# A state-space block's skip term: the transposes of x for the second half of the tokens moved ahead of the dt products, and a table load moved ahead of a copy

## The diff under test

In half 1 alone, the turned tiles 0 and 1 come ahead of all products with W_dt, tile 2 behind product 1 and tile 3 behind product 2; product 0 and product 3 have none behind them. They go to banks 6 and 7 instead of 4 and 5. VectorE takes their products with D in the same order: tiles 0 and 1 ahead of the copy of c_t, tiles 2 and 3 behind dtx of d = 0 and 1. Ahead of the copy of half 1's rows ScalarE applies softplus to one column of `a_neg`, into a tile that nothing reads.

```diff
--- before.py
+++ after.py
@@ -109,7 +109,7 @@
 
 
     TH, QU = NT // NH, HALF // 2
-    FRONT, DBANKS, DOWN_BANKS = ((6, 7), (0, 1)), (4, 5), (2, 3)
+    FRONT, DBANKS, DOWN_BANKS = ((6, 7), (0, 1)), ((4, 5), (6, 7)), (2, 3)
 
     LN_BANKS = {1: FRONT, 2: FRONT, 3: ((0, 1), (6, 7))}
     X_BANK, XD_AT = 5, 58
@@ -284,6 +284,7 @@
         oT = [part(P_AT + P_RING * PER_CHUNK * P + NT * C + HALF * i, HALF) for i in range(1)]
         o_rec = recip[:, :, :].rearrange("p a i -> p (a i)").rearrange("p (i h) -> p i h", h=HG)
 
+        table = sb("table", [P, 2])
         yT = part(0, CT * T).rearrange("p (k t) -> p k t", k=CT)
 
 
@@ -889,6 +890,8 @@
                         xs_ready[h].step(A(xs[:, d - 1, cols], xs[:, d - 1, cols], ACT.Silu))
 
                 yield place(h, 69)
+                if h:
+                    A(table[:, 0:1], a_neg[:, 0:1], ACT.Softplus).then_inc(ev("table_set"), 1)
                 wait(xd_psum[h], 1)
                 x_rows_ready[h].step(A(x_rows[:, cols], PS[0:XR, X_BANK, :], ACT.Copy))
                 for d in range(DTL):
@@ -1238,7 +1241,7 @@
 
             def times_d(h, i):
                 wait(d_psum[h], i + 1)
-                d_read[h].step(V.tensor_tensor(y_s[:, h * TH + i], whole(DBANKS[i % 2]), d_all[:, :], ALU.mult))
+                d_read[h].step(V.tensor_tensor(y_s[:, h * TH + i], whole(DBANKS[h][i % 2]), d_all[:, :], ALU.mult))
 
             def steps(h):
                 cols = half_cols(h)
@@ -1282,6 +1285,10 @@
                         if j < TAPS - 1:
                             own_(ins)
                     conv_done[h].step(ins)
+                if h:
+                    yield place(h, 69)
+                    times_d(h, 0)
+                    times_d(h, 1)
                 yield place(h, 71)
                 wait(c_psum[h], 1)
                 c_ready[h].step(V.tensor_copy(c_t[:, half_tiles(h), :], PS[:, FRONT[h][1], 0:TH * 2 * S].rearrange(
@@ -1294,7 +1301,10 @@
 
                         wait(b_out[h], 1)
                     dtx_ready[h].step(V.tensor_tensor(dtx[:, d, cols], dt_t[:, d, cols], xs[:, d, cols], ALU.mult))
-                    times_d(h, d)
+                    if h == 0:
+                        times_d(h, d)
+                    elif d < TH - 2:
+                        times_d(h, 2 + d)
 
             def down_weights():
 
@@ -1609,7 +1619,7 @@
                     wait(d_read[h], i - 1)
                 at = (h * TH + i) * P
                 for d in range(DTL):
-                    last = tr(PS[:, DBANKS[i % 2], d * P:(d + 1) * P], xs[:, d, at:at + P], ident[:, :])
+                    last = tr(PS[:, DBANKS[h][i % 2], d * P:(d + 1) * P], xs[:, d, at:at + P], ident[:, :])
                 d_psum[h].step(last)
 
             def steps(h):
@@ -1685,6 +1695,11 @@
                         wait(d_read[0], TH)
                     last = mm(PS[0:XR, X_BANK, :], w_x[:, d, :], xs[:, d, cols], start=(d == 0), stop=(d == DTL - 1))
                 xd_psum[h].step(last)
+                if h:
+                    yield place(h, 68)
+                    wait(dt_ready[0], DTL)
+                    turn_x(h, 0)
+                    turn_x(h, 1)
                 for d in range(DTL):
                     yield place(h, 70 + 3 * d)
                     if d == 0:
@@ -1701,7 +1716,10 @@
                             last = tr(PS[:, FRONT[h][1], i * 2 * S:(i + 1) * 2 * S], x_rows[R:XR, at:at + P],
                                       ident[R:XR, R:XR])
                         c_psum[h].step(last)
-                    turn_x(h, d)
+                    if h == 0:
+                        turn_x(h, d)
+                    elif d and d < TH - 1:
+                        turn_x(h, 1 + d)
 
             def gate_of_x(i):
```

## What the kernel has to compute

```python
xz = x @ W_in.T
xr, z = jnp.split(xz, 2, axis=-1)
xc = conv(xr, conv_w) + conv_b                      # four taps along the tokens
xs = silu(xc)                                       # 512 channels
dt_r, b_sel, c_sel = jnp.split(xs @ W_x.T, [64, 80], axis=-1)
dt = softplus(dt_r @ W_dt.T + b_dt)
def step(h, inp):
    a_bar = jnp.exp(dt_t[:, :, None] * a_diag)
    h = a_bar * h + (dt_t * x_t)[:, :, None] * b_t[:, None, :]
    y = jnp.einsum('bds,bs->bd', h, c_t) + D * x_t
    return (h, y)
return y * silu(z) @ W_out.T
```

## Baseline

| | us |
|---|---|
| time, median of 3 runs (lowest to highest) | 619.73 (614.09 to 622.24) |
| span of the profiled execution, slowest core | 614.5 |
| spans of its 8 cores | 606.4 to 614.5 |
| mean granted TensorE clock of die 0 / die 1 | 0.927 / 0.929 |
| busy in the span: TensorE | 504.1 (82%) |
| VectorE | 427.4 (70%) |
| ScalarE | 286.4 (47%) |
| GpSimd | 296.7 (48%) |

### One profiled run, no edit

How to read it: one execution, slowest core, us unless ns; L and a number is a source line. 1 busy time by engine, 2 the same in 40 slices (tenths; PEclk the granted TensorE clock), 3 DMA queues, 4 the chain that set the end, 5 groups by cost and what they waited for, 6 DMA issues and landing times.

```text
span 614.5 us, 9389 instructions; the slowest of 8 cores (606.4 to 614.5 us)
## 1 busy us (share of the span) xinstructions
PE 504.1 (82%) x3736; PEld 328.4 (53%) x3736; DVE 427.4 (70%) x701; ACT 286.4 (47%) x363; POOL 296.7 (48%) x212
## 2 busy tenths in 40 slices
PE   2999798999899998979989576556666665889997
PEld 2857665555557775654434254344444444575486
DVE  4267397989796235578576899999999999363011
ACT  1223023344336767645543655665566655445300
POOL 1000414999994001001004799999999998203000
PEclk9989599999899999998995858999888888899999
DMA  8964775200000000000001110010110000000001
GB/s 219 231 221 137 227 193 168 61 4 1 4 1 4 2 2 3 1 2 0 3 0 50 54 70 35 35 69 34 35 68 35 35 35 0 1 2 0 0 22 47
DMA packets 19889, 32.45 MB, mean 53 GB/s; under 512 B 4259, under 2 KB 12963, under 8 KB 19843
## 3 DMA queue, kind: packets, MB, share of 16 engines
q1 hardware_dynamic: 18614, 30.73, 16.9%
q10 hardware_dynamic: 1232, 1.12, 0.5%
HBM read 24.25 MB, written 1.21 MB: 41 GB/s over the span
## 4 chain that ended last, share of the span: by engine, by line
PE 52%; DVE 29%; issue 11%; ACT 3%; DMA 3%; SPq 2%; DVEq 0%; ACTq 0%
DVE arena L1344 8%; DVE arena L1332 6%; DVE slots L1180 6%; PE PS L1592 5%; PE PS L1548 5%; PE PS L1849 4%; PE PS L1839 4%; PE PS L1561 4%; PE PS L1455 3%; PE PS L1799 3%; PE PS L1405 3%; PE PS L1824 2%; DVE cos L1344 2%; PE PS L1777 2%; DMA arena<-in_WqT 2%
## 5 line engine op out<-in xcount | busy, mean ns | idle before, releaser
L752 POOL TENSOR_TENSOR arena<-arena 128x1024 f32<-128x1024 f32 x64 | 149.8, 2369 | 53.9 <-DMA arena<-b_d 48.3
L1799 PE MATMUL PS<-ident,arena 128*128 128x128 f32 x448 | 78.8, 308 | 67.1 <-DVE arena L1332 58.1
L1344 DVE TENSOR_TENSOR_SCAN arena<-PS,arena 128x1024 f32<-128x1024 f32 x56 | 127.1, 2276 | 3.1 <-ACT PS L958 3.1
L1799 PEld LDWEIGHTS PS<-ident,arena 128*128 128x128 f32 x448 | 58.3, 158 | 104.4 <-DVE arena L1332 44.8
L931 ACT ACTIVATE arena<-PS 128x1024 f32<-128x1024 f32 x72 | 73.6, 1024 | 71.0 <-PE PS L1561 54.3
L1180 DVE TENSOR_REDUCE slots<-PS 128x1 f32<-128x512 f32 (+3 forms) x152 | 93.0, 657 | 19.4 <-PE PS L1551 17.6
L958 ACT ACTIVATE PS<-arena,a_neg 128x1024 f32<-128x1024 f32 x64 | 71.4, 1115 | 8.9 <-DVE arena L1344 7.5
L1548 PE MATMUL PS<-arena 96*128 96x512 bf16 (+3 forms) x192 | 58.9, 344 | 7.8 <-DMA arena<-arena 2.9
L1561 PE MATMUL PS<-arena 99*128 99x128 bf16 x576 | 55.9, 221 | 0.0
L1592 PE MATMUL PS<-arena 128*32 128x128 f32 x1152 | 51.7, 282 | 0.0
L1332 DVE SCALAR_TENSOR_TENSOR arena<-PS,c_t,arena 128x512 f32<-128x512 f32 x64 | 46.4, 725 | 3.8 <-PE PS L1799 3.8
(11 more groups left out here) (228 smaller groups left out, 924.3 us busy)
## 6 DMA issues: line engine op xcount, KB each, us to landing
arena<-b_d SPq DMA_DIRECT2D x16, 512.0 KB, 3.3
arena<-arena SPq DMA_DIRECT2D x22, 192.0 KB
arena<-arena SPq DMA_DIRECT2D x22, 64.0 KB
z_first<-in_x SPq DMA_DIRECT2D x2, 512.0 KB, 6.9
arena<-in_WqT SPq DMA_DIRECT2D x1, 1024.0 KB, 12.1
arena<-in_WkT SPq DMA_DIRECT2D x1, 1024.0 KB, 15.5
w_in<-in_WvT SPq DMA_DIRECT2D x1, 1024.0 KB, 18.2
X<-in_L_ffn_W_expT SPq DMA_DIRECT2D x1, 1024.0 KB, 10.4
```

The source lines that it names most:

```text
L752: u_ready.step(pool.tensor_tensor(u_r[n % URING], dtx[:, d], bb[(s + 1) % 2], ALU.mult))
L1344: h_ready.step(V.tensor_tensor_scan(h_r[n % HRING], a_psum[n % 2], u_r[n % URING], 0.0, ALU.mult, ALU.add))
L1799: last = tr(PS[:, TURN_BANKS[n % len(TURN_BANKS)], d * P:(d + 1) * P], h_r[(s * DTL + d) % HRING][:, i * P:(i + 1) * P], ident[:, :])
```

## Timing with the edit

The kernel now needs 0.75% less time.

With the change the kernel takes 615.29 us (median of 16 runs, 610.74 to 642.56) against 619.46 us before in the same runs (16 runs, 614.09 to 651.93). The ratio of after to before is 0.9925, with a 95% interval of 0.9901 to 0.9949, that is 4.6 us. It is faster by 0.75%, and the forecast was 617.0 us, 2.7 us faster. A few runs of every kernel here were disturbed and are left out of the ratios, and of the means where a mean is given.

What follows compares the result with a forecast made beforehand. The half 1 chain from rows copy through four W_dt products, last softplus and first Exp to the first scan was taken as the bound; -3.1 + 0.5, some -2.6 us of 619.7, gave 617.0 us, between 611.5 and 621.3.

Steps and rivals of the forecast that it cites:

- D holds back the first Exp: Between half 1's last softplus and first Exp: taking the last product with D out lets Exp's tables load 3.1 us earlier.
- the cost of the moved turns: Ahead of half 1's last W_dt product: four turns instead of three, 1.1 us more, partly filling idle time; costs 0.2 to 1.0 us.
- a clock that is kept up by the filled gap: TensorE in half 1's stage: filling the rows-copy gap keeps full speed, another 3 us or so; chance 15%.
- the first scan would wait for VectorE's dtx: Behind the first Exp of half 1: the first scan must still wait for dtx, about 338.6 us, which fits Exp's end.
- the load saved in front of softplus: At half 1's rows copy: the softplus table load saved ahead of softplus was already hidden; the copy starts about 0.3 us later.

## Afterwards

### Why the prediction was right in its direction and short in its size

**The main cause of the measured gain is TensorE's clock.** The two sets of transposes that the change puts between the products with W_x and the first W_dt product fill 0.7 us in which TensorE stood idle while ScalarE copied the rows. With that idle time there (the kernel before, and the changed kernel with these transposes behind the first product) the granted clock fell to half within 1.5 us of the rows copy on 15 of 32 cores. With it filled it did so on none of 48. Filling it alone, with eight transposes that nothing reads, took the kernel before to 615.9 us, a ratio of 0.9914 (0.9883 to 0.9946), as much as the whole change in the same set of runs, 0.9908 (0.9889 to 0.9928). These two rest on four runs each and correspond to 621.9 us for the kernel before; against the mean of its 15 runs there, 619.7 us, the means of the two are 3.1 and 3.5 us less. By either reading the fill alone gives most or all of the gain. From the rows copy to the end of the last scan a core of the kernel before took 197.2 to 197.7 us with an early fall and 192.7 to 195.2 without one; with the fill alone it took 193.0 to 195.1 on all 16 cores. As the time is that of the slowest of 8 cores, and in both traces of the kernel before the slowest was one with an early fall, an early fall on a few of the cores is enough to lengthen the whole.

**That D holds back the first Exp was right, to a tenth, but this wait was not the main cause.** The prediction said that the last product with D ends 3.1 us too late for Exp's table load, and took nearly all of its gain from there. On core 6 the distance from the last softplus to the first Exp went from 5.09 to 2.00 us, and with the last two products with D put back the wait came back (3.51 us). Its share in the whole time is not shown. With D out of the wait but the idle time left in, the kernel took 619.4 us, a ratio of 0.999 (0.9947 to 1.0032), which neither shows a gain nor rules out the 2.6 us forecast. There, on the cores with an early fall, the last softplus came at 13.3 us after the rows copy instead of 11.8 to 12.5, since one more turn of 1.1 us at half clock stands ahead of the last W_dt product, and the last scan ended at 196.7 to 196.9 us instead of 197.2 to 197.7, 0.3 to 1.0 us sooner. With the fill in place, D's move shortened the median stretch from the rows copy to the end of the last scan from 194.2 to 193.1 us. To the end of the kernel it went from 288.8 to 286.4 us, but more than half of these 2.4 us lies behind the last scan, in a stretch that takes between 91.8 and 94.7 us on the cores of the kernel before itself. An effect of about 1 us is less than the intervals of the two whole times, 615.9 and 616.4 us, can show. Only on cores that kept the full clock without the fill was D's move worth more: the last scan ended at 191.8 to 192.3 us instead of 192.7 to 195.2. The whole time did not hang on these: in three of the four traces without the fill the slowest core was one with an early fall.

**The step that failed is the cost of the moved turns.** The prediction put it at 0.2 to 1.0 us lost ahead of the last softplus, with the clock at half through the stage as before. On core 6 the last softplus came 2.34 us earlier instead: 11.81 us after the rows copy before, 9.47 after. Two W_dt products instead of none ran in 1.12 us, and the clock fell at 3.7 us instead of 1.3. The prediction had named a clock that is kept up by the filled gap and given it 15%, as a case of its own with 3 us more. Its size was near: up to the end of the last scan the fill alone is worth about 3 us on a core with an early fall. But it came otherwise than as a full clock through the stage: no core had the early fall any more, while only 4 of 16 kept the full clock through all four products, fewer than the 7 of 16 in the kernel before, and the others lost it at 3.5 to 3.8 us. The slowest core gains by this all the same. That the forecast of 617.0 us lies as near to the measured 615.3 as it does is therefore in part luck: most of what it added up came from the wait for D. The clue stood in the trace of before: three of its eight cores kept their full clock through all four products with the same instructions, and on them the first Exp came 13.4 to 13.7 us after the rows copy instead of 16.7 to 17.5. The prediction read one core only, and even there the first product took 1.43 us and the three behind it 2.07, so that the clock fell in this stage and had not been at half all along.

**A second term was missing, on the other side.** From the first scan to the end the changed kernel takes 1.02 us longer on core 6 (272.76 before, 273.78 after), 0.94 of it up to the start of the last scan. The first Exp now comes while the products for the gate z still run at half clock. ScalarE waits 1.44 us for the first of them, copies it, and the second Exp starts 3.05 us behind the first one (339.39 - 336.34) instead of 1.53. VectorE then waits for it: the second scan starts 3.04 us behind the first instead of 2.21, and these 0.8 us are still there at the last scan. Where the clock stayed up, the second Exp followed after 1.53 us in the changed kernel too. The whole stretch from the first scan to the end was 270.8 to 274.4 us on the cores of the kernel before, so that it does not show the loss by itself.

**The sum, mended:** on core 6, -2.3 us (clock, net of the added turn), -3.1 (D) and +1.0 (given back in the scan stage) are -4.4 us. The whole kernel gained 4.6 by its ratio, but that the two agree is chance: in the same pair of traces the stretch from the rows copy to the end changed by between -5.2 and +0.7 us from core to core, and the whole time is that of whichever core is slowest. The forecast had +0.5 for the moved turns and -3.1 for D. The bound in the prediction that the first scan would wait for VectorE's dtx held on the four cores at full clock: there the first Exp came at 8.87 us and the first scan at 10.3 to 11.8 instead of 1.15 us behind it. On core 6 the scan followed Exp after 1.15 us.

**The early table load is no part of the gain.** The prediction called the load saved in front of softplus hidden. In a run without it the first softplus came 0.13 us later, and the first Exp started at 9.0 us on all eight cores, against 8.9 us on the 4 of 16 cores at full clock and 11.4 to 11.7 on the 12 others with it. The load took 1.28 us in every trace. The Trainium skill, "ScalarE: Activation LUTs", section "What ACT_TABLE_LOAD costs", gives 1283 ns for it, which agrees, and puts a drain of about 1380 ns on top for a switch of tables. Here the first Exp starts at 336.34 us, just where the load from 335.04 ends, so that no such addition is seen.

**Of the clock itself,** the sustained readings are 1.00 and 0.50 in the traces of the kernel before and of the changed kernel, with values between only in slices that a change of the clock cuts. In the traces from the other chip a third one, 0.81, held for tens of us on some cores, but not between the rows copy and the first Exp. The Trainium skill, "TensorE: Matmul & The Clock Gate", section "What's actually happening", says that a clock gate has a full and a half level by how busy the engine has been recently. The traces agree on these two levels. The same section says that the gate's watch over the engine runs freely and isn't set by the kernel's start. That fits cores which ran the same instructions at the same spacing, three of eight of them in the kernel before keeping the full clock and five losing it, but no run here shows where that watch stood.

**Still open:** why, with the idle time filled, the clock then fell at 3.5 to 4.5 us on some cores. With the early table load in the kernel it did so on 17 of 24 cores (the whole change twice, and the change with the last two turns and their products with D put back), without it on none of 24 (the fill alone twice, and the whole change without the load), on both chips. TensorE's rows in the changed kernel with and without the load differ by at most 0.1 us ahead of that point. No pair of kernels run side by side differs in the load alone, so that its part is not shown. It is the next thing to try: the change without the load may be faster than the change.

### What to carry to other kernels

Where the granted clock is at half in a stretch on the path, look at what TensorE did just before it fell, on every core and not on one, and at work that can be moved into a short idle time there: here it was worth more than the 3.1 us wait that the change was made for. Cost such a move at both levels of the clock. A wait taken off one path lets the next ones come to light, here the copies of the gate's products between the first two Exps, so follow the engines a few instructions beyond the first that is released.

### What the runs showed that was not expected

- Work added and nothing else changed made the kernel faster: with eight unread transposes (1.04 us of TensorE) it took a mean of 616.6 us instead of 619.7 (ratio 0.9914, 0.9883 to 0.9946).
- An idle time of 0.7 to 0.9 us of TensorE, behind one of 1.2 us, went with a clock that fell within 1.5 us: 15 of 32 cores with it, 0 of 48 with it filled. The same instructions at the same spacing kept the full clock on some cores and lost it on others, in one execution.
- A multiply of VectorE out of and into SBUF took 0.69 us by itself and 2.38 us beside one of GpSimd in the kernel before; in the changed kernel two in a row took 3.39 us together.
